# Unread 512-column products on TensorE at three stage boundaries of an eight-core transformer kernel

### What is the reference?

```python
x = L0_attn_x                                       # (2, 2048, 128)
x = x + 0.5 * top1_experts(layernorm(x))            # 8 experts 128x128, router, softmax
x = x + attention(layernorm(x))                     # one head of 128
x = x + 0.5 * top1_experts(layernorm(x))            # the same weights
x = x + 0.5 * top2_ffn(layernorm(x))                # 8 experts 128 -> 512 -> 128, relu
x = x + gated_delta_layer(layernorm(x))
x = x + 0.5 * top2_ffn(layernorm(x))
return x
```

### Which lines change?

A helper puts products of 512 columns (a weight by another, repeated four times) into a bank of PSUM that nobody reads. They stand at the end of a mixer (6 in the first, 12 in the second, behind two waits that make sure of a free bank), at the start of attention (14), at its end (6), at the start of the second mixer (20) and at the start of the top-2 mixture (12). A stage's other instructions are the same. The second top-2 mixture, which has `splits`, gets none.

```diff
+def unread_products(nc, psum, bank, W, count):
+    for _ in range(count):
+        nc.tensor.matmul(psum[:, bank, :], W.wkh[:], W.wqh[:].unsqueeze(1).to_broadcast([P, GT, D]), start=True, stop=True)
...
 first_mixture, TensorE
+                if opening is None:
+                    unread_products(nc, psum, 7, W, 20)
                 ro.tensor_front(pe)
...
                         experts(g, k)
+                pe.wait_ge(x_ready, TILES - 3)
+                pe.wait_ge(side_ready, (TILES - 3) * (E // 2))
+                unread_products(nc, psum, 0, W, 6 if opening is not None else 12)
...
 attention, TensorE
+                unread_products(nc, psum, 7, W, 14)
                 fr.tensor_transpose(pe, 0)
...
                 back(PAIRS - 1)
+                unread_products(nc, psum, 4, W, 6)
...
 second_mixture, TensorE
+                if splits is None:
+                    unread_products(nc, psum, 7, W, 12)
                 ro.tensor_front(pe)
```

### Where does the old version spend its time?

The page is one execution under the profiler, slowest core; times in us unless marked ns, Lnnn a source line. Parts: engine busy times, 40 slices in busy tenths (PEclk is TensorE's granted clock), DMA queues, the critical chain, the costliest instruction groups (busy, mean ns, idle before and its releaser), DMA issues. The chain is left out here.

```text
span 725.6 us, 14700 instructions; the slowest of 8 cores (721.6 to 725.6 us)
## 1 busy us (share of the span) xinstructions
PE 601.5 (83%) x5633; PEld 491.7 (68%) x5633; DVE 510.0 (70%) x1240; ACT 452.7 (62%) x1069; POOL 187.4 (26%) x241
## 2 busy tenths in 40 slices
PE   3986689999959949999999999798955737766896
PEld 3765579999858748887778778586733636645674
DVE  6598668688734997677787877772579973257795
ACT  2374566767603646888888888555477832234894
POOL 4194720000021763011110110554331010023640
PEclk9997999999985977999999999889987677557999
DMA  5600110000007001111110110000000001060121
GB/s 137 205 1 0 59 59 2 1 1 1 1 2 220 15 1 44 76 59 59 58 60 0 59 59 0 2 0 1 0 4 3 5 4 33 4 188 16 46 43 44
DMA packets 23574, 28.50 MB, mean 39 GB/s; under 512 B 3592, under 2 KB 17744, under 8 KB 22224
## 3 DMA queue, kind: packets, MB, share of 16 engines
q1 hardware_dynamic: 20688, 26.30, 12.0%
q10 hardware_dynamic: 2816, 1.25, 0.6%
HBM read 25.11 MB, written 2.44 MB: 38 GB/s over the span
## 5 line engine op out<-in xcount | busy, mean ns | idle before, releaser
L1074 DVE TENSOR_TENSOR ffn_hl<-ffn_hf,ffn_hh 128x512 fp32r<-128x512 f32 x160 | 121.9, 794 | 47.4 <-ACT ffn_hh L1189 45.6
L1183 ACT ACTIVATE ffn_hf<-psum,b1T 128x512 f32<-128x512 f32 x160 | 108.7, 687 | 28.9 <-PE psum L75 25.7
L1189 ACT ACTIVATE ffn_hh<-ffn_hf 128x512 fp32r<-128x512 f32 x160 | 95.6, 623 | 0.0
L75 PE MATMUL psum<-ffn_xh,ffn_w1h 128*128 128x512 f32 x152 | 62.4, 410 | 2.7 <-DVE ffn_hl L1074 1.9
L75 PE MATMUL psum<-ffn_xh,ffn_w1l 128*128 128x512 f32 x160 | 64.4, 403 | 0.0
L748 DVE TENSOR_TENSOR attn_pTl<-psum,attn_pTh 128x512 fp32r<-128x512 f32 x64 | 42.3, 684 | 29.9 <-ACT attn_pTh L844 29.9
L75 PE MATMUL psum<-ffn_hh,ffn_w2l 128*128 128x512 f32 x160 | 63.0, 394 | 0.0
L75 PE MATMUL psum<-ffn_hh,ffn_w2h 128*128 128x512 f32 x152 | 60.9, 401 | 1.2 <-DVE ffn_hl L1074 1.2
L75 PE MATMUL psum<-ffn_xl,ffn_w1h 128*128 128x512 f32 x152 | 60.9, 401 | 0.0
L75 PE MATMUL psum<-ffn_hl,ffn_w2h 128*128 128x512 f32 x152 | 59.5, 391 | 0.0
L844 ACT ACTIVATE attn_pTh<-psum 128x512 fp32r<-128x512 f32 x64 | 36.8, 598 | 29.3 <-PE psum L910 29.1
(11 more groups left out here) (466 smaller groups left out, 1541.9 us busy)
## 6 DMA issues: line engine op xcount, KB each, us to landing
ffn_coef_rows<-coef_scratch SPq DMA_DIRECT2D x8, 1024.0 KB, 4.8
gd_expert_w<-in_L_ffn_w_dram SPq DMA_DIRECT2D x9, 256.0 KB, 7.7
expert_w<-in_L_ffn_w_dram SPq DMA_DIRECT2D x2, 1024.0 KB, 10.5
expert_w<-in_L_ffn_w_dram SPq DMA_DIRECT2D x8, 256.0 KB, 4.5
ffn_coef_rows<-coef_scratch SPq DMA_DIRECT2D x8, 256.0 KB, 4.6
tap_highs<-attn_tap_high SPq DMA_DIRECT2D x4, 256.0 KB, 2.4
tap_lows<-attn_tap_low SPq DMA_DIRECT2D x4, 256.0 KB, 2.9
taps_high<-tap_highs SPq DMA_DIRECT2D x1, 1024.0 KB, 9.2
```

What stands on the lines that cost most here:

```text
L75: ins = pe_nc.tensor.matmul(out, a, b, start=(start and n == 0), stop=(stop and n == 2), skip_group_check=skip)
L1074: nc.vector.tensor_tensor(hl[:, n % 2, c, :], hf[:, c, :], hh[:, n % 2, c, :].bitcast(F32), ALU.subtract)\
L1183: nc.scalar.activation(hf[:, c, :], psum[:, HB[c], :], ACT.Relu, bias=W.b1T[:, e * FC + c:e * FC + c + 1]).then_inc(hf_ready, 1)
L1189: nc.scalar.activation(hh[:, n % 2, c, :], hf[:, c, :], ACT.Copy).then_inc(hh_ready, 1)
```

### How fast was the old version?

| | |
|---|---|
| median of the runs | 726.09 us |
| profiled execution, time | 727.34 us |
| its span, slowest core | 725.6 us |
| mean granted TensorE clock of that core | 0.894 |
| TensorE idle from its last product of the first mixer to its first transpose of attention | 7.81 us |
| TensorE idle from attention to the second mixer | 7.68 us |
| TensorE idle from the second mixer to the top-2 mixture | 7.78 us |
| one 512-column product to the next, granted clock 0.50 / 1.00 | 0.43 / 0.23 us |
| four transposes, granted clock 0.50 / 1.00 | 1.12 / 0.60 us |
| granted clock 0.50 before the first mixer's end to the attention's products | about 56.5 to 66.7 us |

### What was expected?

The prediction took half-clock TensorE to bound the fronts in the mixtures, VectorE attention's front. Terms of 5.5, 3.5 and 1 to 1.5 us, sum 10.2 less 0.2, gave 716, taken as 716.5 us; range 711.5 to 722.5.

### Faster or slower?

The edit hardly moved the run time (-0.47%).

The changed kernel took 723.89 us, the median of 11 runs, beside 726.39 us for the kernel before, the median of 11; the ratio is 0.9953 with a 95% interval of 0.9932 to 0.9973. The forecast was 9.6 us less. In some executions of any of these kernels the cores of one die show a lower clock and the time is some per cent longer (two of the eleven here); the ratios, spans and profiles of this document leave such runs out, the medians keep them. By the ratio the kernel is faster by about 3.4 us, which is 0.47% (0.27 to 0.68%).

A forecast was written before the change was run, and what follows sets the result against it.

The forecast's parts named there:

- that the clock would hold through the fronts: Fronts after the three boundaries: once unread products fill the waits, TensorE stays at full clock, as in the first mixer's front.
- this risk: The clock may fall again inside a front; for this the forecast was taken as 716.5 us instead of 716.
- The price of the clock: Gain from full clock in the fronts: 5.5 us in the second mixer, 3.5 us in the top-2 mixture.
- 5.5 us in the second mixer: Second mixer's front: transposes, router products and twelve large products take half the time, coefficients' transpose comes 5.5 us sooner.
- 3.5 us in the top-2 front: Top-2 mixture: VectorE's last logits come about 3.5 us sooner and the serial selection behind them moves along.
- some 4 us: At the boundaries: the time after dense products begin until TensorE's granted clock comes back from 0.50.
- Attention, 1 to 1.5 us: Attention's front, bound by VectorE: shorter transposes and first products give 1 to 1.5 us.
- The way to be slower: Clock falls before unread products run; the 20 last 8.6 us, delay transposes 4 us: 732 us; slower by over 0.5%, chance 0.05.

### Why was the prediction wrong?

**The main cause of the outcome.** The kernel became 0.47% faster where 1.3% were forecast, and on the mean of the cores the larger part of the gain is not the clock's. The 142 added TensorE instructions (70 products, their weight loads and two waits) move the points at which TensorE stalls in the gated delta scan, about 300 us later, most likely for want of instructions: a run of 256 small products that had two stalls of 1.9 and 1.8 us inside it then has one. The scan went from 111.46 to 107.88 us, 3.58 of the 4.58 us that the mean of the cores' spans lost; that one run of products and its stalls account for 2.10 us. With 70 products that do next to nothing, in idle time and with the clock as low as before, the kernel took 0.9963 of its time (0.9949 to 0.9978) and the scan 107.6 us; with 127 of them, 256 instructions, the stalls fell as before, the scan took 110.6 us and the ratio was 1.0006 (0.9983 to 1.0029). The clock at the boundaries is the other part: the change with its number of instructions made up to 256 still took 0.9966 (0.9953 to 0.998), 2.0 us less on the mean of the cores, where the 70 small products alone gave 2.8.

**The step that failed: that the clock would hold through the fronts.** The forecast took it that unread products in the waits keep TensorE at full clock, and that the transposes, the router products and the first large products behind them then run at full clock too. But the clock fell again inside the fronts, on core 0 at about 223.4 us in the second mixer and 267.7 us in the top-2 mixture, and the last sixteen router products took 3.42 us as before, not 1.7. The forecast named this risk and gave it 0.5 us; of the 9.0 us forecast for these two fronts 0.54 came. The reason given for the clock to hold was that the first mixer's own front, with the same small work, had a granted clock of 1.00. The clock column was read there without the durations. TensorE's timeline of the kernel before, core 4, start of the span:
```profile
8.81 1.08 PE L178 MATMUL psum<-ident,mix_xn 128*128 128x128 f32 x4 [8.81 <-DVE mix_xn L168]
...
15.31 1.09 PE L178 MATMUL psum<-ident,mix_xn 128*128 128x128 f32 x4 [1.56 <-DVE mix_xn L168]
...
19.05 3.42 PE L345 MATMUL psum<-rw,mix_xT 128*128 128x8 f32 x16
```
Four transposes take 1.08 or 1.09 us and sixteen router products 3.42 us. Where the column says 0.50, in the second mixer, they take 1.09 to 1.12 and 3.42 us; at full clock four transposes took 0.60 us and eight router products 0.95. That front ran at half speed while the column said 1.00. In the Trainium skill, TensorE: Matmul & The Clock Gate, section The HAM clock gate, half rate is the default state, which activity releases, and the same section warns that the trace's clock records are not fully to be trusted; the durations here agree with both. The evidence for the forecast was evidence against it.

**The price of the clock.** The forecast put it at 5.5 us in the second mixer and 3.5 us in the top-2 front. In the change itself these terms came to 0.31 and 0.23 us, as only the idle wait and the first transposes, which VectorE releases, and some router products ran at full clock. Whether the prices were right is shown only within bounds. With sixteen more unread products among the router products of each of the two fronts, the second mixer had no time at half clock and took 43.98 us for 46.26, and the top-2 front took 20.65 us on the cores that kept the clock, for 21.82: 2.3 and 1.2 us less. Each four of the added products took TensorE about 1.0 us, so if all of them stood in the path the clock alone was worth at most 6.3 and 5.2 us, an estimate from these rows. Both prices lie between, and a gain of their size was not reached. The return of the clock was also read as too fast, "some 4 us" after dense products begin: in the second mixer of the kernel before, core 4, it came 5.4 us after the first 512-column product (228.60 to 233.98 us).

**Attention, 1 to 1.5 us.** Shorter transposes and first products at its start were to give this. The half-clock time there fell from 10.2 us (13.6 on one core) to at most 3.4, but the stage took 158.91 us for 158.97. On core 0 the fourteen unread products ran at half clock and took 5.06 us, so the first transpose came 4.93 us behind the stage's start instead of 4.05 us (core 4 before); the second group's came 6.24 us behind it in both, so this delay was made up at once. Where the faster front's gain went in the rest of the stage was not traced; the cores' stages spread from 157.94 to 160.51 us, and this stays open.

**The way to be slower** that the forecast named, unread products that run at half clock and hold the front back, happened in small on some cores: in the second mixer the 20 products took 6.44 us on core 0 and 4.80 us on core 4.

**What the forecast had no term for** was the stalls in the scan, which it put at nothing without a reason. Their idle time was in the trace of before, as "issue" (TensorE waits for nothing that the profile shows), 16 to 18 times and 24 to 27 us in all on the five cores looked at between 540 and 645 us (12 or 13 times and 20 to 23 us after). Nobody who only reads the stages that a change touches will see them. That they gave time back here is luck; with the change made up to 256 instructions the gain was 0.34%. The range, 711.5 to 722.5 us, missed the 723.89 us measured.

### What carries over to other kernels?

A granted clock of 1.00 counts only if the durations agree: compare one shape with itself elsewhere in the trace before resting a forecast on it. Filling a wait with dense products brought the clock to the wait, not to the sparse work behind it; to speed that up the products have to stand among it. And where a late stage consists of hundreds of small products, an instruction added or removed ahead of it can move its stalls, so a gain of half a per cent needs a control with the same number of instructions before it is put down to the change, and the number itself is a thing to tune.

### What did the runs show of the hardware?

- In the run of 256 products of 32 columns TensorE (core 4 of each kernel) stalled for 1.5 to 2.1 us at places 128 products apart (128 of them took 1.93 us at 1.2 GHz), and 142 added instructions moved these places by 71 products. Where 128 products took longer by themselves (4.88 us for 128 of 96 columns, core 4 before) there was no such stall. What inside the supply takes this time is not shown, only the spacing and that instruction packets of 16.4 kB run beside it.
- The placement also goes with the clock in the scan. On the mean of the cores TensorE had 65.0 us at half clock in the scan before, 52.6 to 53.3 us in the three kernels with 142 instructions, with wide products or without, and 64.4 to 65.3 us in the four with 256 (lost clock counted as half clock). Within one kernel, cores with 10 us more of it had scans about 1 us longer (a fit over the 64 core traces), so an estimate puts about 1.1 us of the scan's 3.6 us down to this clock, as a result of the placement, and the rest to the stalls themselves; no run took the two apart.
- Transposes and router products that kept TensorE busy 2.00 of 2.00 us (224 to 226 us after, core 0) did not bring the clock back from 0.50. It came back under products of 512 columns, 5.5 us after the first of them in the second mixer (228.05 to 233.60 us) and 4.6 us in the top-2 mixture (276.78 to 281.39 us).
